# A graph network's relation stage that reads a stored sum and PSUM directly, and a first stage with its slots dealt anew

## What was changed

The second attention layer loads the spilled x[dst] rows, adds them to its change straight from PSUM on VectorE and stores the sum in a new table, own, beside delta. The relation stage loads own in place of x[dst] and delta, normalizes it from there, and loads it a second time for the result (before, a copy inside SBUF). It reads the transposed rows and the messages from PSUM, without ScalarE's copies, and the kinds of the edges as rows that a DMA spreads over 128 partitions, without TensorE's two small matmuls for it. In the first stage the slots are dealt anew: two blocks and one node unit a turn up to turn 20, then one block and two units, or three units each fourth turn. 8 of the 50 pieces are copied during the setup, issued by ScalarE. GpSimd's code in the relation stage is unchanged.

```diff
@@ -278,6 +278,12 @@
             eng.dma_start(tab["end"][NB, :, :], no_edge[:, :]).then_inc(stored, 16)
             eng.dma_start(tab["at"][NB, :, :], no_edge[:, :]).then_inc(stored, 16)
             eng.wait_ge(stored, 7 * 16)
+
+        @block.scalar
+        def _(eng):
+            eng.wait_ge(loaded, 80)
+            for k in range(EARLY_PIECES):
+                copy_rows(eng, keep, inp, tab, k)
 
         @block.vector
...
+
+def slots_of(t):
+
+
+    if t < PLACE_FROM:
+        return "ddn"
+    return "nnn" if t == NB - 1 or (t - PLACE_FROM) % 4 == 3 else "dnn"
+
+
+SLOTS = "".join(slots_of(t) for t in range(NB))
 
 
 def slot_block(n):
 
 
-    return n // 3 if 0 <= n < STEPS and n % 3 == 0 else None
+    return SLOTS[:n].count("d") if 0 <= n < STEPS and SLOTS[n] == "d" else None
 
 
 def slot_unit(n):
 
 
-    return 2 * (n // 3) + n % 3 - 1 if 0 <= n < STEPS and n % 3 > 0 else None
+    return SLOTS[:n].count("n") if 0 <= n < STEPS and SLOTS[n] == "n" else None
+
...
-                    for k in range(3 * t, min(3 * t + 3, PIECES)):
+                    for k in range(EARLY_PIECES + 3 * t, min(EARLY_PIECES + 3 * t + 3, PIECES)):
                         copy_rows(eng, keep, inp, tab, k)
                 if n == 45:
...
         @block.gpsimd
         def _(eng):
-            for b in range(NB):
+            def gather(b):
                 s = b % XD
                 if b >= XD:
-                    eng.wait_ge(h_ready, 3 * (b - XD) + 1)
+                    eng.wait_ge(h_ready, block_slot(b - XD) + 1)
                     eng.wait_ge(spilled[s], 16 * (b // XD))
                 for j in range(J):
                     at = b * J + j
                     eng.indirect_dma_start(
                         xd[s][:, j, :], None, inp["x"][:, :],
                         bass.IndirectOffsetOnAxis(ap=keep["dst_at"][:, at:at + 1], axis=0)).then_inc(gathered[s], 16)
-                if b == PLACE_FROM:
+
+            def place(at):
+                eng.indirect_dma_start(
+                    tab["aug"].rearrange("n (k a) -> (n k) a", a=1),
+                    bass.IndirectOffsetOnAxis(ap=keep["place"][:, at:at + 1], axis=0),
+                    keep["numbers"][:, at:at + 1].bitcast(m.fp32), None,
+                    bounds_check=N * AW - 1, oob_is_err=False).then_inc(placed, 16)
+
+            for t in range(NB):
+                for n in range(3 * t, 3 * t + 3):
+                    b = slot_block(n)
+                    if b is not None:
+                        gather(b)
+                if t == PLACE_FROM:
                     eng.wait_ge(keep["aug_copied"], 16 * PIECES)
-                first = PLACES * (b - PLACE_FROM)
-                for at in range(max(first, 0), min(first + PLACES, TILES) if b < NB - 1 else TILES):
-                    eng.indirect_dma_start(
-                        tab["aug"].rearrange("n (k a) -> (n k) a", a=1),
-                        bass.IndirectOffsetOnAxis(ap=keep["place"][:, at:at + 1], axis=0),
-                        keep["numbers"][:, at:at + 1].bitcast(m.fp32), None,
-                        bounds_check=N * AW - 1, oob_is_err=False).then_inc(placed, 16)
+                if t >= PLACE_FROM:
+                    first = PLACES * (t - PLACE_FROM)
+                    for at in range(first, min(first + PLACES, TILES) if t < NB - 1 else TILES):
+                        place(at)
             eng.wait_ge(placed, 16 * TILES)
 
...
+                    eng.dma_start(xd[c % 2][:, :], tab["xd"][c, :, :]).then_inc(xd_loaded[c % 2], 16)
+                c = t - LAG - 2
                 if on(c):
                     eng.wait_ge(delta_copied, c + 1)
                     eng.dma_start(tab["delta"][c * BE:c * BE + BE, :].rearrange("(j p) f -> p j f", p=128),
                                   delta[c % 2][:, :].rearrange("p (j f) -> p j f", f=F)).then_inc(stored[c % 2], 16)
+                    eng.wait_ge(own_ready, c + 1)
+                    eng.dma_start(tab["own"][c, :, :], own[c % 2][:, :]).then_inc(own_stored[c % 2], 16)
             for u in range(2):
                 eng.wait_ge(stored[u], 8 * NB)
+                eng.wait_ge(own_stored[u], 8 * NB)
             eng.wait_ge(at_stored, 16)
 
...
@@ -1579,6 +1616,12 @@
                     after(eng, x2_ready, c - 1)
                     after(eng, avg_ready, c)
                     average(eng, link, avg, p_ft, wide, stay, c).then_inc(avg_ready, 1)
+                c = t - LAG - 2
+                if on(c):
+                    eng.wait_ge(delta_copied, c + 1)
+                    eng.wait_ge(xd_loaded[c % 2], 16 * (c // 2 + 1))
+                    after(eng, own_stored[c % 2], 16 * (c // 2))
+                    eng.tensor_tensor(own[c % 2][:, :], p_delta[c % 2][:, :], xd[c % 2][:, :], ALU.add).then_inc(own_ready, 1)
 
         @block.scalar
...
@@ -1642,6 +1685,7 @@
                     eng.wait_ge(x1f_loaded[c % 2], 16 * (c // 2 + 1))
                     eng.wait_ge(x2_ready, c + 1)
                     after(eng, delta_copied, c - 1)
+                    after(eng, own_ready, c - 1)
                     eng.matmul(p_delta[c % 2][:, :], keep["ones3"][:, :], keep["bm3"][:, :, :], start=True, stop=False)
                     for j in range(J):
...
-                eng.dma_start(x[u][:, J:, :].rearrange("p j f -> p (j f)"), tab["xd"][b, :, :]).then_inc(x_loaded[u], 16)
-                eng.dma_start(own[u][:, :, :], edge_rows_of(tab["delta"], b)).then_inc(x_loaded[u], 16)
+                eng.dma_start(x[u][:, :, :].rearrange("p j f -> p (j f)"), tab["xs"][b, :, :]).then_inc(x_loaded[u], 16)
+
+            def load_own(b, u):
+                eng.dma_start(own[u][:, :, :].rearrange("p j f -> p (j f)"), tab["own"][b, :, :]).then_inc(own_loaded[u], 16)
 
             def step(b, u, on):
                 v = 1 - u
@@ -1714,21 +1759,27 @@
                     eng.wait_ge(gathered[u], nth(64, b, u))
                     load_at(b + 2, u)
                 if on(1):
-                    eng.wait_ge(msg_ready, b)
+                    eng.wait_ge(agg_ready, b)
                     eng.sem_inc(sync_go, 1)
-                    eng.dma_start(kinds[v][:, :], tab["kinds"][:, bass.ds((b - 1) * BE, BE)]).then_inc(rows_loaded[v], 16)
+                    eng.dma_start(kinds[v][:, :, :], tab["kinds"][:, bass.ds((b - 1) * BE, BE)].partition_broadcast(128)).then_inc(rows_loaded[v], 16)
                 if on(2):
                     eng.wait_ge(rows_left, b - 1)
                     eng.sem_inc(sync_go, 1)
                     eng.dma_start(ends[u][:, :], tab["end"][b - 2, :, :]).then_inc(ends_loaded[u], 16)
+                if on(-1) and on(0):
+                    if on(1):
+                        eng.wait_ge(h_ready, b)
+                        eng.sem_inc(sync_go, 1)
+                    load_own(b + 1, v)
                 if on(1):
-                    eng.wait_ge(y_ready, b + 1)
                     eng.wait_ge(res_ready, b)
-                    eng.dma_start(y_own[v][:, :, :], y[v][:, J:, :]).then_inc(y_kept[v], 16)
+                    eng.sem_inc(sync_go, 1)
+                    eng.dma_start(y_own[v][:, :, :].rearrange("p j f -> p (j f)"), tab["own"][b - 1, :, :]).then_inc(y_kept[v], 16)
 
             load_at(0, 0)
             load_at(1, 1)
             load_x(0, 0)
+            load_own(0, 0)
             steps(eng, NB, 2, step, ahead=2)
             eng.wait_ge(at_loaded[0], 8 * NB + 16)
...
-                        eng.scalar_tensor_tensor(of_rel[:, r, :], p_kind[u][:, :], float(r), hT[u][:, 0, :],
+                            eng.wait_ge(hT_ready, b - 1)
+                            eng.wait_ge(rows_loaded[u], nth(16, b - 2, u))
+                        eng.scalar_tensor_tensor(of_rel[:, r, :], kinds[u][:, 0, :], float(r), p_hs[u][:, :],
                                                  ALU.is_equal, ALU.mult).then_inc(of_rel_ready, 1)
 
                 def sums():
                     if on(3):
-                        eng.wait_ge(msg_copied, b - 2)
-                        eng.wait_ge(same_ready, b - 2)
-                        eng.tensor_tensor_scan(agg[v][:, :], p_same[:, :], message[:, :], agg[u][:, BE - 1:BE],
+                        eng.wait_ge(msg_ready, b)
+                        eng.tensor_tensor_scan(agg[v][:, :], kinds[v][:, 1, :], p_msg[v][:, :], agg[u][:, BE - 1:BE],
                                                ALU.mult, ALU.add).then_inc(agg_ready, 1)
 
...
                 def y_rows(k):
-                    if on(0) and k == 0:
-                        if on(2):
-                            eng.wait_ge(y_kept[u], nth(16, b - 2, u))
-                        eng.wait_ge(x_loaded[u], nth(48, b, u))
+                    if on(0) and k == 1:
+                        eng.wait_ge(x_loaded[u], nth(16, b, u))
...
                         for g in groups:
-                            last = eng.bn_stats(norm.raw[u][:, g, :], y[u][:, g, :])
+                            if g == J:
```

(117 more changed lines are left out.)

## The program it belongs to

```python
h = jnp.maximum(_layernorm(x, axis=-1), 0.0)
x = x + _L0_gnn_ref(h, src, dst, edge_weight, ...)     # two attention layers, then [x1, x2] @ Wm + bm
h = jnp.maximum(_layernorm(x, axis=-1), 0.0)
x = x + _L1_gnn_ref(h, edge_index, edge_type_8, ...)   # 8 relations, mean over edges of one relation and dst
...
W = jnp.einsum('rb,bio->rio', comp, basis)
msg = einsum('ni,rio->rno', x, W)[edge_type, src]
out = segment_sum(msg * norm[seg][:, None], dst) + x @ root + bias
return jnp.where(out >= 0, out, alpha * out)
```

## Where the time went without the edit

| | before |
|---|---|
| time, median of 3 | 3888.01 us (3887.78 to 3891.43) |
| profiled execution | 3886.76 us |
| its span | 3885.0 us |
| TensorE busy | 3090.5 us, 80% |
| VectorE busy | 2715.4 us, 70% |
| ScalarE busy | 1824.1 us, 47% |
| GpSimd busy | 2347.6 us, 60% |
| mean granted clock of TensorE | 0.922 |
| DMA, mean over the span | 156 GB/s |

### Its profile

One profiled execution on the slowest core, in us unless ns is written; L12 is line 12 of the kernel. 1 busy time (PEld: TensorE's weight loads), 2 busy tenths in 40 slices (PEclk: granted clock), 3 DMA queues, 4 the chain that ended last, 5 costly groups with the idle time before them and its releaser, 6 DMA issues. The chain is left out here.

```text
span 3885.0 us, 52983 instructions
## 1 busy us (share of the span) xinstructions
PE 3090.5 (80%) x13631; PEld 1753.6 (45%) x13631; DVE 2715.4 (70%) x7654; ACT 1824.1 (47%) x4246; POOL 2347.6 (60%) x2356
## 2 busy tenths in 40 slices
PE   0587879999988457778547999858888888888887
PEld 0354655655555223334224666534444444444443
DVE  3587768766666347877623655649999989989896
ACT  0354556655556247778402444434444444444442
POOL 0533777777777577774057777315666666666664
PEclk9898889999999669989856999989999999999999
DMA  6997354544443348877554677653343443434342
GB/s 44 328 380 263 117 192 139 160 134 140 136 142 119 86 116 248 251 241 245 177 37 126 193 212 207 174 165 103 106 119 110 121 122 114 125 112 125 117 123 69
DMA packets 516740, 605.95 MB, mean 156 GB/s; under 512 B 124145, under 2 KB 330055, under 8 KB 514500
## 3 DMA queue, kind: packets, MB, share of 16 engines
q1 hardware_dynamic: 441284, 481.90, 40.3%
q0 software_dynamic: 75264, 121.82, 12.5%
HBM read 327.32 MB, written 260.18 MB: 151 GB/s over the span
## 5 line engine op out<-in xcount | busy, mean ns | idle before, releaser
L1950 PE MATMUL rg_p_msg<-rg_of_rel,keep_wrel 128*128 128x512 f32 x1568 | 782.0, 601 | 0.1
L1745 POOL DMA_INDIRECT rg_far<-tab_delta,rg_at_edge x392 | 385.5, 983 | 452.3 <-issue 323.0
L858 POOL DMA_INDIRECT fi_xd<-in_x,keep_dst_at x392 | 404.7, 1032 | 299.7 <-issue 113.4
L1537 POOL DMA_INDIRECT g_x<-tab_x,keep_at x392 | 380.2, 970 | 284.1 <-POOLq L1423 164.9
L1786 DVE SCALAR_TENSOR_TENSOR rg_of_rel<-rg_p_kind,rg_hT 128x512 f32<-128x512 f32 x784 | 532.5, 681 | 1.8 <-ACT rg_hT L1893 1.8
L1758 POOL DMA_INDIRECT out<-rg_res,rg_ends x392 | 400.6, 1022 | 167.2 <-issue 142.9
L865 POOL DMA_INDIRECT tab_aug<-keep_numbers,keep_place x392 | 389.0, 992 | 176.9 <-issue 119.2
L1272 POOL DMA_INDIRECT g_x<-tab_aug,keep_src_at x392 | 387.4, 988 | 150.9 <-issue 115.2
L1889 ACT ACTIVATE rg_h<-rg_y,rg_shift,rg_scale 128x128 f32<-128x128 f32 x784 | 312.3, 481 | 338.0 <-DVE rg_shift L353 338.0
L742 ACT ACTIVATE fi_h<-fi_xd,fi_shift,fi_scale 128x128 f32<-128x128 f32 x392 | 161.4, 482 | 344.9 <-DVE fi_shift L731 343.0
L742 ACT ACTIVATE fi_h<-fi_y,fi_shift,fi_scale 128x128 f32<-128x128 f32 x784 | 320.2, 480 | 0.1
(11 more groups left out here) (243 smaller groups left out, 6349.9 us busy)
## 6 DMA issues: line engine op xcount, KB each, us to landing
tab_aug<-in_x_aug SPq DMA_DIRECT2D x50, 1031.2 KB, 15.2
fi_y<-in_x SPq DMA_DIRECT2D x196, 256.0 KB, 3.0
out<-fi_res SPq DMA_DIRECT2D x196, 256.0 KB
g_wide<-g_weight SPq DMA_DIRECT2D x196, 256.0 KB
tab_xd<-fi_xd SPq DMA_DIRECT2D x98, 256.0 KB, 3.3
tab_xs<-g_x SPq DMA_DIRECT2D x98, 256.0 KB, 3.7
tab_x1f<-g_x1f SPq DMA_DIRECT2D x98, 256.0 KB, 4.2
tab_x<-g_x1e SPq DMA_DIRECT2D x98, 256.0 KB, 4.4
```

The source lines that it names most:

```text
L858: eng.indirect_dma_start(xd[s][:, j, :], None, inp["x"][:, :], bass.IndirectOffsetOnAxis(ap=keep["dst_at"][:, at:at + 1], axis=0)).then_in ...
L1537: eng.indirect_dma_start(x[s][:, j, :], None, tab["x1"][:, :], bass.IndirectOffsetOnAxis(ap=keep["at"][:, at:at + 1], axis=0)).then_inc(ga ...
L1745: eng.indirect_dma_start(far[u][:, j, :], None, tab["delta"][:, :], bass.IndirectOffsetOnAxis(ap=at_edge[u][:, j:j + 1], axis=0)).then_inc ...
L1950: last = eng.matmul(p_msg[u][:, :], keep["wrel"][:, r, :], of_rel[:, r, :], start=(r == 0), stop=(r == R - 1))
```

## Expected

It took the DMA engines to bound the first stage before 352 us and GpSimd after, TensorE next, and GpSimd's loop to limit the relation stage; -70 + 10 + 25 - 15 = -50 us gave 3838 us, range 3785 to 3890.

## Measured

The kernel now needs 6.4% more time.

The changed kernel takes 4141.97 us (median of 4, 4137.52 to 4146.41) where the kernel before took 3889.72 us beside it: a ratio of 1.064 (95% interval 1.0612 to 1.0669), slower by 252 us. The span of its profiled execution is 4136.5 us against 3885.0 us.

A forecast was written before the change was run, and what follows sets the result against it.

The forecast's parts named there:

- First stage, setup aside: First stage: moving 80 gathers into GpSimd's idle early time, with copies issued early, saves 70 us; TensorE becomes the bound.
- the part behind the early stretch: First stage from 352 us on: 104 us off GpSimd, 60 us more for TensorE, which bounds it near 870 us.
- Setup: Setup before the first stage: the copies issued early hold up its many small stores, 10 us lost.
- Second layer: Second attention layer: 51 MB more loads and stores within some 390 us, and TensorE waiting for VectorE's add, cost 25 us.
- the saturated rate: DMA at 356 GB/s in the first stage before 352 us; the second layer was forecast to reach 323 GB/s.
- The way it named for a slower end: Second layer saturates the DMA engines (60 us) while TensorE holds the first stage to 30 us saved: 3915 us; slower 0.13.
- Relation stage: Relation stage: work leaves VectorE and ScalarE, but GpSimd's full, unchanged loop of 12.8 us a block limits the saving to 15 us.

## Looking back

### Why the prediction was wrong

The main cause of the 252 us is a ring of waits that the change closed in the second attention layer. SyncE issues that layer's loads and stores from one queue, in order. The new load of x[dst] stands there ahead of the store of delta and waits for VectorE's new sum of the next block; the store lands late, ScalarE's copy of the next but one block waits for its buffer, and the sum that SyncE waits for waits behind that copy. Each block pays one such turn: 7.94 us a block instead of 4.98, and 920 us for the layer instead of 623. With the load moved behind the stores and a third buffer for delta, all else as changed, the layer took 650.3 us and the kernel 3870.51 us, 0.9946 of the kernel before (interval 0.9928 to 0.9963): some 270 of the layer's 297 us were the ring. The kernel before, with only such a wait put ahead of its delta store, became slower by 209 us, in a single run in which late loads of x1 behind that wait cost time too.

- **First stage, setup aside: 70 us saved forecast, 47 measured.** The mechanism was right: GpSimd ran 164 indirect DMAs in the early stretch instead of 84 and ended its share of the stage 96 us sooner (its last writes start at 1173.6 against 1269.7 us), and TensorE became the bound, busy 400 of 400 us from 800 to 1200 us. Most of what GpSimd saved, it then waited out: 100.3 us before its next stage began, where it was 31.8. The term was over-sized: the part behind the early stretch was to fall by 53 us, from 923 to near 870, and fell by 36, from 950 to 914 us when taken to the next stage's first gather. The prediction's own sum, 823 us of TensorE and 60 more, gives 883 and not 870. And from 361 to 600 us GpSimd's queue was still full (186 us busy, 175 gaps of 0.3 us) and TensorE busy only 194 of 239 us, so that TensorE, with 20 more node units there, went on after GpSimd had ended.
- **Setup: 10 us lost forecast, 19.6 measured.** The first gather starts at 118.7 instead of 99.1 us. Eight early copies of 1 MB share the DMA engines with the setup's stores; issuing one of these, 512 KB of zeros, held SyncE's queue for 37.4 us instead of 16.9, and the next went out at 96.1 instead of 74.9 us. The early copies were not run alone, so this is read from the two traces only.
- **Second layer: 25 us lost forecast, 297 measured. This is the step that failed.** The prediction said that 51 MB more in 390 us come near the saturated rate and put 25 us on it. It counted bytes and busy time and named VectorE's addition as a new wait of TensorE, but it put at nothing, without a reason, what a store waits for that stands in SyncE's queue behind a load with a new wait. That wait cost some 270 us. With the ring opened the layer took 27.2 us more than before (650.3 against 623.1), at 286 GB/s and a DMA share of 0.91. That is near the 25 forecast, but no run took these 27 us apart into traffic, sum and the rest, so the agreement does not show that the price was right for its reason.
- **The way it named for a slower end was not the one that came.** It held that saturated DMA engines would cost 60 us there. In the slow layer DMA moved only 187 GB/s, less than the 195 of the same half before. Taking 50 of the 51 MB away, with the stores issued first, made a block only 0.09 us shorter (5.81 against 5.90 us).
- **Relation stage: 15 us saved forecast, 22 measured.** Right: GpSimd's unchanged loop of eight indirect DMAs and one wait for the scatters set the pace, 12.64 us a block against 12.79, which is some 14 us over 98 blocks; the rest of the 22 was not taken apart. VectorE's busy share fell from 90% to 87%, and it now waits 155 us in 95 waits for the gathered rows, where it was 71 us in 65. The addition, copies and matmuls taken out turned into idle time.

The page "DMA: Bandwidth & Descriptors" of the Trainium skill says in its section on the anatomy of one DMA, which describes the DMAs of GpSimd, that a semaphore wait happens on the issuing sequencer, before the DMA is dispatched, and that completion is told only when the last byte has landed. The trace agrees for SyncE's DMAs: its queue stood 371 of 600 us at the load's wait, with the ready store behind it, and in one turn picked from the trace ScalarE's copy, which waits for the store to land, began 3.83 us after the store was issued.

The page "Perfetto Trace Analysis" of the Trainium skill says in its section on the roofline that a kernel low in both matmul use and memory use is bound by stalls and dependencies. The layer's half fits it, with DMA at 187 GB/s (share 0.64) and TensorE busy 535 of 771 us, though neither is very low.

### What to carry to other kernels

A queue that issues DMAs in order passes on the wait of each entry to all behind it: when a load with a new wait is put into it, follow every store behind it to the engine that needs its buffer free, and see whether that engine stands ahead of what the load waits for. Put stores that are ready ahead of loads that must wait, and give a buffer that a store reads one more copy where the ring still spans two blocks; here either alone gave back about 200 us, both together about 270. A stretch in which every engine and the DMA engines are below their limits, as here at shares of 0.64 and less for DMA and 0.69 for TensorE, is read from its waits, not from its bytes.

### What was not expected of the hardware

The DMA engines took the added traffic nearly free: with the ring opened, the layer's half went from 195 to 286 GB/s, at a share of 0.91, for 0.21 us more a block (5.19 against 4.98). TensorE's mean granted clock followed the waits: 0.97 in the half before, 0.81 in the changed kernel, where TensorE idled between blocks, and 0.96 with the ring opened; the same work of some 2,300 matmuls was busy 435, 535 and 437 us. A mean of 0.81 lies between the two levels of 2.4 and 1.2 GHz, so part of the half ran at the lower one; with the ring opened the clock was back where it had been.
